# Perceiver layer on one core: the second value projection moved ahead of the old unit's last context, and a new order of jobs in the first unit

**Trace summary.** One profiled execution on the slowest core, in us unless ns is written; L12 is line 12 of the kernel. 1 busy time (PEld: TensorE's weight loads), 2 busy tenths in 40 slices (PEclk: granted clock), 3 DMA queues, 4 the chain that ended last, 5 costly groups with the idle time before them and its releaser, 6 DMA issues.

```text
span 3421.4 us, 55894 instructions
## 1 busy us (share of the span) xinstructions
PE 3285.3 (96%) x19648; PEld 2878.1 (84%) x19648; DVE 1954.3 (57%) x3400; ACT 1606.1 (47%) x3513; POOL 1338.6 (39%) x1397
## 2 busy tenths in 40 slices
PE   7999999999999989989999999999999999899899
PEld 6888888888888878877878888888888788888787
DVE  5555556555563277784265555665555633777732
ACT  4444444444443366763344444444444433767632
POOL 5334344343343254453153433443333432544521
PEclk9999999999999999999999999999999999999999
DMA  3111111110111223322220111111111112232211
GB/s 108 53 34 49 34 49 32 35 49 28 46 38 50 68 78 73 78 71 75 80 78 28 48 36 39 45 32 46 37 34 49 35 59 76 65 84 67 68 58 38
DMA packets 87648, 183.87 MB, mean 54 GB/s; under 512 B 28816, under 2 KB 36112, under 8 KB 86480
## 3 DMA queue, kind: packets, MB, share of 16 engines
q1 hardware_dynamic: 84032, 170.65, 16.9%
q0 software_dynamic: 3472, 11.33, 1.0%
HBM read 138.79 MB, written 8.39 MB: 43 GB/s over the span
## 4 chain that ended last, share of the span: by engine, by line
PE 82%; DVE 8%; ACT 3%; POOL 3%; issue 2%; SPq 0%; DMA 0%; ACTq 0%; DVEq 0%; POOLq 0%
PE ring L1442 69%; PE ring L1462 6%; PE scores L1442 4%; PE ring L1713 3%; DVE nms L1058 2%; DVE nm L1056 2%; POOL hT_lo L560 1%; ACT probs L777 1%; POOL probs L576 1%; PE scores L1696 1%; DVE arena L1023 1%; DVE res L1052 1%; DVE tmp L1047 1%; POOL arena L702 0%; DVE res L1105 0%
## 5 line engine op out<-in xcount | busy, mean ns | idle before, releaser
L1442 PE MATMUL ring<-w_hi,arena 128*128 128x512 f32 x2176 | 736.4, 397 | 13.4 <-POOL arena L705 6.1
L543 POOL TENSOR_TENSOR w_lo<-w_raw,w_hi 128x1024 fp32r<-128x1024 f32 (+1 forms) x224 | 507.3, 2269 | 354.9 <-ACT w_hi L755 354.9
L576 POOL TENSOR_SCALAR probs<-probs,rc 128x256 f32<-128x256 f32 (+1 forms) x768 | 413.5, 556 | 446.6 <-DVE rc L1062 445.9
L777 ACT ACTIVATE probs<-scores,nms 128x257 f32<-128x257 f32 (+1 forms) x768 | 411.8, 542 | 253.9 <-DVE nms L1058 250.1
L560 POOL TENSOR_TENSOR arena<-tmp,arena 128x512 fp32r<-128x512 f32 x128 | 169.0, 1320 | 857.6 <-ACT arena L772 857.6
L1442 PEld LDWEIGHTS ring<-w_hi,arena 128*128 128x128 f32 x2176 | 412.0, 189 | 102.2 <-POOL arena L705 6.6
L1442 PE MATMUL ring<-hT_hi,w_hi 128*128 128x512 f32 (+1 forms) x1280 | 475.0, 371 | 7.5 <-POOL w_lo L543 3.7
L1442 PE MATMUL ring<-hT_lo,w_hi 128*128 128x512 f32 (+1 forms) x1280 | 472.8, 369 | 0.0
L1442 PE MATMUL ring<-hT_hi,w_lo 128*128 128x512 f32 (+1 forms) x1280 | 472.8, 369 | 0.0
L1442 PE MATMUL ring<-w_lo,arena 128*128 128x512 f32 x1088 | 429.8, 395 | 0.0
L1052 DVE TENSOR_TENSOR res<-ring,res 128x512 f32<-128x512 f32 x416 | 285.4, 687 | 226.3 <-PE ring L1442 219.5
(11 more groups left out here) (100 smaller groups left out, 6019.1 us busy)
## 6 DMA issues: line engine op xcount, KB each, us to landing
w_raw<-wsets SPq DMA_DIRECT2D x208, 512.0 KB, 3.5
vr_raw<-vrows SPq DMA_DIRECT2D x52, 256.0 KB, 3.8
arena<-arena SPq DMA_DIRECT2D x32, 256.0 KB
arena<-q_st SPq DMA_DIRECT2D x224, 32.0 KB, 1.8
arena<-gel SPq DMA_DIRECT2D x112, 64.0 KB, 2.0
arena<-tmp SPq DMA_DIRECT2D x112, 64.0 KB, 2.0
res<-x SPq DMA_DIRECT2D x16, 256.0 KB, 3.8
latents<-res POOLq DMA_DIRECT2D x4, 1024.0 KB, 4.8
```

The costliest lines, as they stand in the source:

```text
L543: ins = g.tensor_tensor(W[1][:, lo:lo + width], w_raw[:, lo:lo + width], f32(W[0][:, lo:lo + width]), ALU.subtract)
L576: ins = g.tensor_scalar(dst[:, q, :], dst[:, q, :], rc[:, j, q:q + 1], 1.0, ALU.mult, ALU.mult)
L777: ins = a_.activation(dst[:, q, :], S[sp][:, q, 0:width], ACT.Exp, bias=nms[:, j, q:q + 1], scale=scale, accum_out=rsum[:, j, q:q + 1])
L1442: ins = t_.matmul(dst, lhs[a], rhs[b], start=(k == 0), stop=(k == n - 1))
```

**Starting point.**

| what | before |
|---|---|
| median of 3 executions | 3424.04 us |
| the profiled execution's own time | 3423.25 us |
| its span | 3421.4 us |
| TensorE matmuls (PE), busy | 3285.3 us, 96% |
| VectorE (DVE), busy | 1954.3 us, 57% |
| ScalarE (ACT), busy | 1606.1 us, 47% |
| GpSimd (POOL), busy | 1338.6 us, 39% |
| mean granted TensorE clock | 0.992 |
| PE's share of the chain that ended last | 82% |

**Computes.**

```python
def _L1_xattn_ref(x, latents, attention_mask, q_w, q_b, kv_w, kv_b, ...):   # x: the context, 8x256x512; NH, DH = 16, 32
    h = jnp.concatenate([x, latents], axis=1)
    q = (latents @ q_w + q_b).reshape(b, k_len, NH, DH)
    kv = (h @ kv_w + kv_b).reshape(b, p + k_len, NH, DH, 2)
    kmat, v = (kv[..., 0], kv[..., 1])
    attn = jnp.einsum('bkhd,bnhd->bhkn', q, kmat) / DH
    attn = jnp.where(full_mask[:, None, None, :], attn, -jnp.inf)
    attn = jax.nn.softmax(attn.astype(jnp.float32), axis=-1).astype(q.dtype)
    attn_out = jnp.einsum('bhkn,bnhd->bkhd', attn, v).reshape(b, k_len, H)
    attn_out = attn_out @ out_w + out_b + residual
    ...
```

**Change tried.** In every unit but the first, the job `v(u, 1)` moves from behind the last context of unit u-1 (`c(u-1, 7)`) to ahead of it; both splits `y(u, 0)` and `y(u, 1)` then follow that context, each in one instruction as before. At the start of a half, `q(0, 1)` and `k(0, 1)` move ahead of the two value projections and take the staged path through DMAs; the row additions to `res` (`add_row`) spread over the first two units, and the load and the split of the output weights come later. `stack_done` becomes two semaphores.

```diff
--- before.py
+++ after.py
@@ -76,18 +76,20 @@
 
 
 def l1_plan():
-    plan = [("q", 0, 0), ("k", 0, 0), ("v", 0, 0), ("y", 0, 0), ("v", 0, 1), ("y", 0, 1),
-            ("q", 0, 1), ("s", 0, 0), ("s", 0, 1), ("k", 0, 1)]
+    plan = [("q", 0, 0), ("k", 0, 0), ("q", 0, 1), ("k", 0, 1), ("v", 0, 0), ("y", 0, 0), ("v", 0, 1), ("y", 0, 1),
+            ("s", 0, 0), ("s", 0, 1)]
     for u in range(UNITS):
         for h in range(G1):
             nu, nh = u + (h + 2) // G1, (h + 2) % G1
             if nu < UNITS:
                 plan.append(("s", nu, nh))
             plan += [("t", u, 2 * h), ("t", u, 2 * h + 1)]
+            if u and not h:
+                plan.append(("v", u, 1))
             if u or h:
                 plan.append(("c", u, h - 1) if h else ("c", u - 1, G1 - 1))
             if u:
-                plan += {0: [("y", u, 0), ("v", u, 1), ("y", u, 1)], 1: [("x", u - 1, 1)], 3: [("o", u - 1, 0)],
+                plan += {0: [("y", u, 0), ("y", u, 1)], 1: [("x", u - 1, 1)], 3: [("o", u - 1, 0)],
                          4: [("o", u - 1, 1)]}.get(h, [])
             if h == 6:
                 plan.append(("x", u, 0))
@@ -102,7 +104,7 @@
 
 L1_PLAN = l1_plan()
 L1_JOBS = [e for e in L1_PLAN if e[0] not in "sxy"]
-L1_PARTS = [e for e in L1_PLAN if e[0] in "qk" and e[1] == 0]
+L1_PARTS = [("q", 0, 0), ("k", 0, 0)]
 PUT = 4 * 16
 NPA = 2 * G1 + 4
 
@@ -334,7 +336,8 @@
         ch_done, cl_done = sem("ch_done"), sem("cl_done")
         part_hi = sem("part_hi")
         qh_put, ql_put, kh_put, kl_put = map(sem, ("qh_put", "ql_put", "kh_put", "kl_put"))
-        stack_done, init_done, mask_st = sem("stack_done"), sem("init_done"), sem("mask_st")
+        stack_done = [sem(f"stack_done{i}") for i in range(2)]
+        init_done, mask_st = sem("init_done"), sem("mask_st")
         row_done = sem("row_done")
         passed = sem("passed")
         const_done, id_done = sem("const_done"), sem("id_done")
@@ -358,7 +361,7 @@
             return s.h * LN_HALF + {0: 0, 1: 2, 2: 4, 4: 6}[s.phase] + p
 
         def puts(s, u, i):
-            return (s.h * (UNITS - 1) + u - 1) * 2 + i
+            return s.h * (2 * UNITS - 1) + 2 * u + i - 1
 
         def walk(eng, do):
             for times, group in SEGS:
@@ -418,7 +421,7 @@
                 alone(sp)
                 sp.dma_start(f32(mask_row), mask_raw).then_inc(mask_st, 16)
                 for kind, u, i in L1_PLAN:
-                    if kind == "q" and u:
+                    if kind == "q" and (u or i):
                         sp.wait_ge(hi_done, s.job((kind, u, i)) + 1)
                         alone(sp)
                         for f in range(4):
@@ -432,7 +435,7 @@
                         sp.wait_ge(hi_done, s.job((kind, u, i)) + 1)
                         sp.wait_ge(mask_st, 16 * (s.h + 1))
                         alone(sp)
-                        if u:
+                        if u or i:
                             for f in range(4):
                                 sp.dma_start(f32(lk[i][KH, f, :]), f32(k_put[0][f * DH1:(f + 1) * DH1, :])).then_inc(kh_put, 16)
                             sp.wait_ge(ring_free, s.job((kind, u, i)) + 5)
@@ -441,17 +444,17 @@
                                 sp.dma_start(f32(lk[i][KL, f, :]), f32(k_put[1][f * DH1:(f + 1) * DH1, :])).then_inc(kl_put, 16)
                             sp.wait_ge(qh_put, PUT * (puts(s, u, i) + 1))
                             alone(sp)
-                        sp.dma_start(f32(lq[i][QH2, :, :]), f32(lq[i][QH, :, :])).then_inc(stack_done, 16)
+                        sp.dma_start(f32(lq[i][QH2, :, :]), f32(lq[i][QH, :, :])).then_inc(stack_done[i], 16)
                         sp.dma_start(f32(lk[i][MASK_AT:MASK_AT + 1, :, 0:SEQ]),
                                      f32(mask_row[:, b * SEQ:(b + 1) * SEQ]).unsqueeze(1).broadcast_to([1, 4, SEQ])
-                                     ).then_inc(stack_done, 16)
-                        if u:
+                                     ).then_inc(stack_done[i], 16)
+                        if u or i:
                             sp.wait_ge(kh_put, PUT * (puts(s, u, i) + 1))
                             alone(sp)
-                        sp.dma_start(f32(lk[i][KH2, :, :]), f32(lk[i][KH, :, :])).then_inc(stack_done, 16)
+                        sp.dma_start(f32(lk[i][KH2, :, :]), f32(lk[i][KH, :, :])).then_inc(stack_done[i], 16)
                     if kind == "c":
                         k = 2 + u // HB
-                        if (u, i) == (0, 3):
+                        if (u, i) == (1, 0):
                             load_next(WO, 1)
                         if u % HB == 3 and i == 0:
                             load_next(WQ, k)
@@ -687,13 +690,13 @@
                     if kind == "t" and i % 2 == 0:
                         if (u, i) != (UNITS - 1, 2 * G1 - 2):
                             norm_of(u * G1 + i // 2 + 1)
-                        if u == 0:
-                            if i // 2 % TP == 0:
-                                pool.wait_ge(lat_st[i // 2 // TP], 16 * (s.h + 1))
+                        if u < NP and i // 2 in (1, 2, 5, 6):
+                            if i == 2:
+                                pool.wait_ge(lat_st[u], 16 * (s.h + 1))
                                 pool.wait_ge(ph_ld, 32 * (s.h * PHASES + 3 + 1))
                                 alone(pool)
-                            add_row(i // 2)
-                    if kind == "t" and (u, i) == (1, 0):
+                            add_row(u * TP + (1, 2, 5, 6).index(i // 2))
+                    if kind == "t" and (u, i) == (NP, 0):
                         pool.wait_ge(row_done, NT * (s.h + 1))
                         alone(pool)
                         phase_load(4)
@@ -711,8 +714,8 @@
                             w_lo_part(WK, n + 1, i, 2)
                         if u % HB == 3 and i in (3, 4):
                             w_lo_part(WV, n + 1, i - 3, 2)
-                        if (u, i) in ((0, 1), (0, 2)):
-                            w_lo_part(WO, n, i - 1, 2)
+                        if (u, i) in ((0, 4), (0, 5)):
+                            w_lo_part(WO, n, i - 4, 2)
                         if (u, i) in ((HB, 5), (HB, 6)):
                             w_lo_part(WO, n, i - 5, 2)
                     if (kind, u, i) == ("c", UNITS - 1, 3):
@@ -942,19 +945,19 @@
                         act.wait_ge(ring_free, s.job(("c", u, 4 * i + 3)) + 5)
                         a_.activation(lc[0][:, i, :], csum[:, i, :], ACT.Copy).then_inc(ch_done, 1)
                         continue
-                    if kind == "q" and u:
+                    if kind == "q" and (u or i):
                         if puts(s, u, i):
                             act.wait_ge(qh_put, PUT * puts(s, u, i))
                         act.wait_ge(ring_full, s.job(e) + 1)
                         a_.activation(q_put[0], ring[s.bank(e)][:, 0:SEQ], ACT.Identity,
                                       bias=pa[:, 2 * G1 + i:2 * G1 + i + 1]).then_inc(hi_done, 1 + s.outputs_after(e))
-                    if kind == "k" and u:
+                    if kind == "k" and (u or i):
                         if puts(s, u, i):
                             act.wait_ge(kh_put, PUT * puts(s, u, i))
                         act.wait_ge(ring_full, s.job(e) + 1)
                         a_.activation(k_put[0], ring[s.bank(e)][:, :], ACT.Identity,
                                       bias=pa[:, 2 * G1 + 2 + i:2 * G1 + 3 + i]).then_inc(hi_done, 1 + s.outputs_after(e))
-                    if kind in "qk" and not u:
+                    if kind in "qk" and not (u or i):
                         bank = ring[s.bank(e)]
                         act.wait_ge(ring_full, s.job(e) + 1)
                         dst, hi, width = (lq[i], QH, SEQ) if kind == "q" else (lk[i], KH, KEYS1)
@@ -1338,16 +1341,19 @@
                     if kind in "sxy":
                         continue
                     bank = ring[s.bank(e)]
-                    if kind == "q" and u:
+                    if kind == "q" and (u or i):
                         if puts(s, u, i):
                             dve.wait_ge(ql_put, PUT * puts(s, u, i))
                         lo_of(s, None, e, q_put[0], q_put[1], pa[:, 2 * G1 + i:2 * G1 + i + 1], bank[:, 0:SEQ])
-                    if kind == "k" and u:
+                    if kind == "k" and (u or i):
                         if puts(s, u, i):
                             dve.wait_ge(kl_put, PUT * puts(s, u, i))
-                        dve.wait_ge(vl_done, s.h * 2 * UNITS + 2 * u)
+                        if u:
+                            dve.wait_ge(vl_done, s.h * 2 * UNITS + 2 * u)
+                        else:
+                            dve.wait_ge(tmp_done, s.stage0() + 2)
                         lo_of(s, None, e, k_put[0], k_put[1], pa[:, 2 * G1 + 2 + i:2 * G1 + 3 + i])
-                    if kind in "qk" and not u:
+                    if kind in "qk" and not (u or i):
```

(6 more changed lines are left out.)

**Outcome.** The edit cost 1.0% of the run time.

| what | before | after |
|---|---|---|
| median | 3424.11 us (4 executions) | 3459.61 us (4 executions, 3456.68 to 3463.49) |
| ratio, 95% interval | | 1.0103 [1.0091, 1.0115] |
| the profiled execution's own time | 3423.25 us | 3461.4 us |
| its span | 3421.4 us | 3459.6 us |
| TensorE matmuls, busy | 3285.3 us | 3300.6 us |

The account below looks back on a forecast made before the run. TensorE, 96% busy, was taken to set the end, so only changes to its waits counted. From 3424 us, +8 us at boundaries and +6 us net in the first units gave 3438 us, range 3426 to 3449 us.

Parts of the forecast that it names:

- The wait at a boundary: At each new unit's context 0, both value splits follow the old unit's last context: wait about 2.15 us instead of 1.57 us.
- the wait was priced at its own length: At the unit boundaries, the longer wait for the value split costs +0.6 us, fourteen times, +8 us.
- The first unit: Staging waits on VectorE put the first context at about 1233 instead of 1228.6: +4.5 us in each half, net +6 us.
- The 1.5 us given back: First unit: fewer 32-partition instructions on ScalarE and VectorE, no row additions between GpSimd's normalisations: about -1.5 us each half.
- The strongest way to the other side: Both splits finish under the next scores, the 21.9 us of waits shrink by two thirds, first unit loses nothing: 3409 us.

**Why the prediction was wrong.**

The prediction had the direction, the longer wait at a boundary and the stall in the first unit. It expected +8 us from the boundaries and +6 us from the first units, 3438 us in all, and 3459.6 us was measured; in the profiled executions the boundaries cost 25.7 us and the first units 9.1 us.

- **Main cause.** Putting the second value projection of a unit ahead of the old unit's last context takes away the work that hid the value split. The projection used to run while the first value tile was split; now both tiles wait for the last context, and TensorE has only the scores and transposes to do. With this part alone the kernel took 3451.3 us against 3423.2 us, +28.1 us, and this is the larger share of the 35.5 us. In the profile of the whole change the boundaries cost 25.7 us, of which 13.2 us are longer waits and the rest is mostly TensorE at its lower clock behind them.
- **The wait at a boundary** was forecast at 2.15 us instead of 1.57 us, by adding up one high split and the two low splits behind the last context, less about 1.5 us of scores and transposes. The trace shows 2.21 us at 10 of 14 boundaries. This step held.
- **The step that failed: the wait was priced at its own length**, "+0.6 us, fourteen times, +8 us". Two things were left out. At two boundaries of each half ScalarE splits the next weights (1.04 us) between the last context and the values, which used to happen under the projection; there the wait is 3.25 us, and the waits grew by 13.2 us in all. And the longer idleness costs clock: behind waits of 1.57 us no boundary of 14 lost it; behind waits of 2.21 us and 3.25 us it fell to the lower level at 10 of 14, to 0.57 to 0.66 over the 4 us from the first context's start, and the unit took about 1.5 us longer, some 15 us in all. TensorE's busy time grew by as much, 15.3 us, with the same matmuls. When 12 matmuls of the next projection were put under the split, the waits fell by 16.7 us but the time by 30.1 us, to 3429.5 us, and every boundary with a wait of 0.82 us kept the full clock.
- The Trainium skill, page "TensorE: Matmul & The Clock Gate", section "Part 1: The HAM clock gate (the "warmup" mystery)", says of the array's clock that "the default state is throttled, and activity releases the throttle", and that the activity is observed in a window that runs freely and isn't reset by the kernel. The traces agree as far as they go: in the changed kernel every fall within the layer began during an idleness of 1.78 us or more or within 2 us of its end, and waits of 2.21 us met one at six boundaries and not at four.
- **The first unit** was forecast at +4.5 us in each half less 1.5 us given back, +6 us in all. The two first units took 9.1 us more in the profile of the changed kernel, and 8.2 us more where this part stood alone. That kernel took 3437.5 us, +14.3 us, but some of it arose elsewhere in its profile, 4.3 us between the two perceiver layers. The mechanism was the one forecast: VectorE stood 9.1 us on the DMA copies of the low part of k(0, 1), the second k projection of the first unit, and TensorE about 10 us. With the value projections ahead of that projection again and the staged path kept, that wait fell from about 10.1 to 3.55 us in each half and the time from 3459.6 to 3443.8 us. The size that was off is the delay: the first context came 5.9 us later, not 4.5 us. Behind the long idleness scores and transposes ran at the lower level, two score matmuls in 1.22 us instead of 0.63 us, which is part of it; the whole is not accounted for. The 1.5 us given back is about right: of two waits for GpSimd's normalisation, 1.75 and 1.64 us, one of 1.78 us is left, and from the first context to the next unit's took 38.78 us instead of 39.27 us in the first half, which is 1.1 us less once the 0.64 us longer wait at its end is taken off (1.6 us less in the second half). The move of the row additions and of the output weights was not tried apart from the rest.
- **The strongest way to the other side**, both splits finishing under the next scores, did not happen: scores and transposes fill about 1.4 us, the two splits need 3.56 us.

What stays open: the parts measured alone sum to 42.4 us, not 35.5 us; in their profiled executions the stretches of the layer account for 20.9 and 8.2 us, and for 34.8 us in the whole change, so the surplus is not seen there. In the profiled executions about 3.3 us of the difference arose before the perceiver layer starts, in code that the change does not touch; there one wait for the exponentials was 4.6 us long instead of 3.0 us. In the other kernels the layer started between 1.5 us earlier and 2.1 us later than before the change, so such shifts go both ways. No run explains either. Which of the boundaries lose the clock differs from trace to trace (10 of 14 in the changed kernel, 8 with the boundary part alone). That this makes the spread of the times, 3442.0 to 3452.9 us for the boundary part alone, is not shown: executions of 3442.0 and 3450.9 us had the same mean granted clock, 0.988.

**What to carry to other kernels.**

A single-buffered tile is refilled only behind its last reader, so the independent work belongs behind that reader, where it hides the refill, and not ahead of it. Price an added wait on TensorE by the granted clock of stretches behind waits of that length, not by the wait alone: here waits that grew by 0.94 us on average (13.2 us over 14) cost 2.0 us a boundary (28.1 us over 14). Before moving a job past another, walk every engine's list between the two, since a weight split or a shared staging buffer that used to be hidden ends up on the path.

**What the runs showed of the hardware.**

- How often TensorE's granted clock fell to the lower level within 4 us of the first context behind one wait, at the unit boundaries, about 38 us apart. Each fall in the changed kernel cost about 1.5 us.

| wait | kernels | boundaries | falls |
|---|---|---|---|
| 0.82 us | more work under the split | 10 | 0 |
| 1.57 us | before; first unit alone | 28 | 0 |
| 1.85 us | more work under the split | 2 | 1 |
| 2.21 us | changed; boundary part alone; value projections first | 30 | 14 |
| 3.25 to 3.34 us | changed; boundary part alone; value projections first; more work under the split | 14 | 14 |

- A batch of four 32-partition DMA copies keeps SyncE's queue 2.42 us when nothing holds it up, so the 16 copies of a staged pair of projections take about 10 us, and a buffer that the last of them reads is free 1.5 us after the last batch is issued (1226.44 to 1227.94).
